# The layernorm's square and sum of squares placed two projection tiles later in a grouped-query attention stage

## The edit

ScalarE's square of the centred chunk no longer stands at the list's mean entry; it stands right behind the copy of projection tile 5 out of its bank. VectorE's sum of the squares stands behind rotary tile 5, where it stood behind rotary tile 4 (in the first round behind rotary tile 3). The mean's matmul, VectorE's centring subtract, and all that follows the variance keep their places.

```diff
@@ project_a (ScalarE)
                     dst, b = vT7[:, m - NR7, :], bias("v_b", m - NR7)
                 a.activation(dst, g_ps, ACT.Identity, bias=b).then_inc(QA.done(f"ev{m}"), 1)
+                if m == 5:
+                    ln_a1(a, d, sq2)
             elif what == "rope":
...
-            elif what == "mean":
-                ln_a1(a, d, sq2)
             elif what == "var":
                 ln_a2(a, d, r_ps)
@@ VectorE, first round
                     project_v(v, 0, 0, h_chunk(1), what, m, i)
-                    if (what, m) == ("rope", 3):
+                    if (what, m) == ("rope", 5):
                         ln_v3(v, 0, sq2)
@@ VectorE, attend
                                     project_v(v, c + 1, 1 - slot, nxt, what, m, part)
-                                    if (what, m) == ("rope", 4):
+                                    if (what, m) == ("rope", 5):
                                         ln_v3(v, c + 1, sq2)
```

## The computation

```python
def _layernorm(x, axis=-1, eps=1e-05):
    m = jnp.mean(x, axis=axis, keepdims=True)
    v = jnp.var(x, axis=axis, keepdims=True)
    return (x - m) / jnp.sqrt(v + eps)
...
xq = (x @ wq + bq).reshape(B, S, H, D)       # H = 32 heads of D = 32
xk = (x @ wk + bk).reshape(B, S, KV, D)      # KV = 8
xv = (x @ wv + bv).reshape(B, S, KV, D)
q = _rope(xq, cos, sin)
k = _rope(xk, cos, sin)
k = jnp.repeat(k, REP, axis=2)               # REP = 4
v = jnp.repeat(xv, REP, axis=2)
scores = jnp.einsum('bqhd,bkhd->bhqk', q, k) / jnp.sqrt(jnp.float32(D))
probs = jax.nn.softmax(scores.astype(jnp.float32), axis=-1)
out = jnp.einsum('bhqk,bkhd->bqhd', probs, v).reshape(B, S, E)
...
h = h + _L3_attn_ref(_layernorm(h, axis=-1), ...)
```

## Where the time went without the edit

| what | value |
|---|---|
| median of 3 runs | 4864.1 us (4862.03 to 4871.34) |
| the profiled execution's own time | 4869.64 us |
| span of its trace | 4867.9 us |
| granted TensorE clock, mean | 0.916 |
| TensorE (PE) busy | 3826.7 us, 79% |
| VectorE (DVE) busy | 3306.8 us, 68% |
| ScalarE (ACT) busy | 1484.4 us, 30% |
| GpSimd (POOL) busy | 1287.1 us, 26% |
| projection matmuls of this stage (L2115) | 2304, started from 3580.7 to 4322.1 us |

### Profiler output for the unedited kernel

One profiled execution on the slowest core, in us unless ns is written; L12 is line 12 of the kernel. 1 busy time (PEld: TensorE's weight loads), 2 busy tenths in 40 slices (PEclk: granted clock), 3 DMA queues, 4 the chain that ended last, 5 costly groups with the idle time before them and its releaser, 6 DMA issues. The chain is left out here.

```text
span 4867.9 us, 85841 instructions
## 1 busy us (share of the span) xinstructions
PE 3826.7 (79%) x34498; PEld 2974.7 (61%) x34498; DVE 3306.8 (68%) x3191; ACT 1484.4 (30%) x2765; POOL 1287.1 (26%) x750
## 2 busy tenths in 40 slices
PE   0389999999989878666776667759978888886888
PEld 0267777777777677544444444436756666665776
DVE  8877666666656654659999999986655554555444
ACT  1343333323210033115444445431123333331000
POOL 2323333333300000005555556540012232320000
PEclk9789999999989999779999989989989999988999
DMA  0321000000110000010000000010010000002000
GB/s 26 119 92 35 28 28 20 28 29 28 75 41 0 0 0 9 0 39 36 36 36 35 9 26 36 35 66 10 0 52 2 2 2 2 2 4 81 19 19 27
DMA packets 31778, 138.01 MB, mean 28 GB/s; under 512 B 3756, under 2 KB 20792, under 8 KB 21848
## 3 DMA queue, kind: packets, MB, share of 16 engines
q1 hardware_dynamic: 31448, 133.35, 7.3%
HBM read 108.58 MB, written 23.70 MB: 27 GB/s over the span
## 5 line engine op out<-in xcount | busy, mean ns | idle before, releaser
L1724 POOL TENSOR_TENSOR arena<-arena 128x1040 f32<-128x1040 f32 x256 | 629.1, 2458 | 1288.0 <-POOLq L1652 860.0
L1822 PE MATMUL banks<-arena 128*128 128x260 f32 x2048 | 568.3, 426 | 223.1 <-DVE arena L1757 222.3
L1822 PEld LDWEIGHTS banks<-arena 128*128 128x128 f32 x2048 | 405.8, 207 | 382.4 <-DVE arena L1757 318.1
L871 PE MATMUL banks<-arena 128*128 128x260 bf16 x4608 | 608.0, 281 | 37.5 <-DVE arena L683 23.3
L325 PE MATMUL banks<-arena 128*128 128x260 bf16 x2048 | 571.7, 279 | 52.2 <-DVE arena L379 20.5
L1745 DVE TENSOR_TENSOR_SCAN arena<-banks,arena 128x1040 f32<-128x1040 f32 x256 | 591.8, 2312 | 8.1 <-issue 4.8
L326 PE MATMUL banks<-arena 128*128 128x260 bf16 x2048 | 566.9, 277 | 0.0
L327 PE MATMUL banks<-arena 128*128 128x260 bf16 x2048 | 566.7, 277 | 0.0
L1785 ACT ACTIVATE banks<-arena 128x256 f32<-128x256 f32 x1024 | 425.8, 463 | 375.7 <-DVE arena L1745 375.7
L871 PEld LDWEIGHTS banks<-arena 128*128 128x128 bf16 x4608 | 435.5, 99 | 150.0 <-ACT arena L934 36.5
L2115 PE MATMUL banks<-arena 128*128 128x260 bf16 x2304 | 316.8, 285 | 39.3 <-DVE arena L379 22.7
(11 more groups left out here) (270 smaller groups left out, 6760.1 us busy)
## 6 DMA issues: line engine op xcount, KB each, us to landing
arena<-bc_scratch SPq DMA_DIRECT2D x8, 4160.0 KB, 13.7
arena<-h_scratch SPq DMA_DIRECT2D x16, 1040.0 KB, 4.8
arena<-in_qkv_w SPq DMA_DIRECT2D x12, 1024.0 KB, 6.9
h_scratch<-arena SPq DMA_DIRECT2D x1, 8320.0 KB, 22.8
out_h<-arena SPq DMA_DIRECT2D x8, 1040.0 KB, 4.6
arena<-in_base_w SPq DMA_DIRECT2D x8, 1024.0 KB, 8.1
h_scratch<-arena SPq DMA_DIRECT2D x6, 1040.0 KB, 3.9
arena<-h_scratch SPq DMA_DIRECT2D x1, 6240.0 KB, 18.7
```

The lines of the kernel that those rows point to most:

```text
L871: mm = pe.matmul(g_ps, w[:, kt, w_part, col:col + P], xs[0][:, x_part, kt, :], start=kt == 0 and w_part + x_part == 0, stop=kt == KT - 1 a ...
L1724: g.tensor_tensor(st[i % ST], ux[:, m, :].unsqueeze(1).broadcast_to([P, UN, CT]), words(BC_AT + slot * BC_W + q * UW, UN, CT), ALU.mult).t ...
L1822: mm = pe.matmul(y_ps, ident, st[i % ST][:, k, :], start=False, stop=q == NU - 1 and k == UN - 1)
```

## Measured

New time over old: 0.9876, so faster.

The kernel is faster: 4809.1 us, median of 4 runs (4799.92 to 4814.72), against 4863.71 us before (median of 4). The ratio is 0.9876, with a 95% interval of 0.9863 to 0.9889. That is 54.6 us by the medians, where 38 us were forecast; the time lies 6 us under the low end of the range.

The account below looks back on a forecast made before the run. TensorE's own path was taken to bound the kernel, idle mainly where another engine's queue is blocked. 7 x (6.5 - 1.2) = 37 us, plus 1 us in the first round: 4864 - 38 = 4826 us, range 4815 to 4842.

Parts of the forecast that it names:

- main cause: Grouped-query stage: ScalarE's square waits 6.5 us a round for VectorE's centring subtract, leaving TensorE idle 6.57 us; change removes it.
- 7 x 6.5 = 45.5 us for the stops: In seven rounds overlapping attention, removing TensorE's stop saves 6.5 us a round, before new waits are charged.
- charge for new waits: 1.2 us a round: square before exponential and copies 0.7 to 1.9 us; sum's 2.42 us wait becomes 2.6 us.
- way to the other side: Late square and late sum of squares make two new 3.8 us stops a round: 8 us slower, 4872 us; chance 0.02.

## Afterwards

### Why the prediction was right in its direction and too small

**The main cause was read rightly.** Before the change, ScalarE waited 6.5 us in each of seven rounds for VectorE's centring subtract, because the square stood at the list's mean entry, ahead of the copies of transposed probabilities that TensorE needed; TensorE stood idle for about 6.6 us there, each time: the wait, and behind it the square and the copy. With the square moved behind projection tile 5 that wait is zero and the longest wait for such a copy is 0.4 us. The proof is the run in which only the wait was put back, with the square left at its new place: 4855.7 us, where the changed kernel would be 4807.5 us beside the same kernel before (4867.8 us). A wait that computes nothing thus costs 48 of the 60 us. The other 12 us are the square itself, which no longer stands between the subtract and the copies: with the wait put back and the square away, each stop was 4.90 us.

**7 x 6.5 = 45.5 us for the stops was right.** TensorE's idle time in the seven rounds fell from 101.6 to 56.5 us, by 45.1 us. The stop was read in one round and multiplied by seven; that was safe because ScalarE's waits of 6.5 us were read six times, at 39.1 us in total, in the stretch from 3680 to 4400 us.

**The charge for new waits was mis-sized.** I charged 1.2 us a round, 8.4 us in all, for the square in front of the exponential and for the sum of squares behind rotary tile 5. Idle time shows 45.5 - 45.1 = 0.4 us of new waits. The square's 1.93 us reach TensorE as 0.28 us before one weight load and hold up no matmul, because TensorE still had 12 projection matmuls (1.51 us) to do there. The sum of squares stops TensorE for 2.42 us at either place; I had 2.6 us for the new place, and the waits for the context add total 20.2 us in both kernels. With the sum moved alone the kernel took 4863.8 us, no different from the 4867.8 us of the kernel before beside it.

**A term was missing: the clock.** The sum counted only idle time, and put the clock at nothing without a reason. But behind each of the seven stops the granted clock read 0.50 for at least the 3.2 us that were looked at, the lower level (1.2 GHz), and at that level the matmuls took 1.6 to 1.8 times as long (eight small ones 1.07 us against 0.65 us, six projection matmuls 1.48 us against 0.84 us). At half rate, 3.2 us cost 1.6 us, or at least 11 us in seven rounds by estimate; TensorE's busy time in the rounds fell by 15.5 us in the profiled pair, for the same matmuls. The run with 50 useless matmuls in each stop shows that it was the idleness that cost this: ScalarE's wait kept its length, the clock stayed at 1.00 behind the stop, and the kernel was 14.6 us faster than before by the ratio of 0.997 (4851.9 against 4867.8 us). The Trainium skill, in "TensorE: Matmul & The Clock Gate", section "HAM oscillation — how this bites in real kernels", describes a kernel in which a recurring idle gap throttles the array anew each time, so that the cost is paid once per gap, as half of the throttled time. The trace agrees: seven gaps of 6.6 us, seven stretches at 0.50. With the idle time, the clock and the first round (54.1 to 53.4 us), the profiled pair gives 45.1 + 15.5 + 0.7 = 61.3 of its 61.9 us. By the medians (54.6 us) the clock's part would be about 9 us.

**The way to the other side did not occur.** It had the late square and the late sum of squares stop TensorE twice a round for 3.8 us. No new stop of that size arose. With the square moved alone and the sum left behind rotary tile 4, the stop at the context add grew from 2.4 to 3.8 us once a round, idle time was 8.5 us more than in the changed kernel, and the kernel took 4819.3 us where the changed kernel would take 4807.5 us (by the ratios, 9.2 us more, with overlapping intervals). The sum's place thus matters once the square has moved, but only for about a sixth of the gain.

So two errors had the same sign, 8 us of charges that did not come and 9 to 15 us of clock that was not counted, and both together put the time below the range.

### What to carry to other kernels

Where several jobs share one in-order list, place each instruction behind the point at which its input is ready, not where its data flow begins: here ScalarE, busy 35% of these rounds (238.1 of 687.4 us), held up TensorE, busy 85% of them, mostly by waiting. Price a stop of TensorE as its length plus any slow stretch behind it, which the granted clock just after the stop shows; and before charging an added instruction to the path, look at what work the consumer still has in hand at that moment. When a producer moves later, move its blocking consumer with it: here that kept 8.5 us of idle time away.

### What had not been expected of the hardware

- With the wait alone put back, the clock was 0.50 behind all seven stops of 4.9 us (as in 3954.3 to 3957.5 us), as it is behind those of 6.6 us. Shortening a stop by a quarter gave back little of the clock's part: busy time in the rounds was 583.3 us there, 585.8 us before and 570.3 us without the stop.
- Useless matmuls in an idle stretch made the kernel faster, 0.997 of the time before, with 38.8 us more of matmuls in the rounds.
- Behind a shorter stop the clock was sometimes low and sometimes not. Behind the stops of 2.4 us at the sum of squares it was low in five rounds of seven before and after the change, and in one of seven with the sum moved alone; behind those of 3.8 us, with the square moved alone, in seven of seven. What decides it for stops of 2.4 us was not tried.
- This shows in the busy time for the same matmuls: 585.8 us before and 578.6 us with the sum moved alone, at idle times of 101.6 and 101.7 us. Some 68 us of the first lay at the lower clock and some 51 us of the second; at half rate the difference is worth about 8 us by estimate. The times of the two kernels show no difference, so one profiled pair says little about a few microseconds of busy time.
